# Five node projections rebuilt as chains, and multiplications of zeros on TensorE ahead of four of them

### Which function is being tuned?

```python
def _layernorm(x, axis=-1, eps=1e-05):
    m = jnp.mean(x, axis=axis, keepdims=True)
    v = jnp.var(x, axis=axis, keepdims=True)
    return (x - m) / jnp.sqrt(v + eps)

def tag_layer(x, rows, cols, vals, W, b, k, activation):      # L0, three layers
    fstack = [x]
    for _ in range(k):
        fstack.append(segment_sum(fstack[-1][cols] * vals[:, None], rows, N))
    h = jnp.concatenate(fstack, axis=-1) @ W.T + b
    ...
def _rgcn_layer(x, edge_index, edge_type, W, root, bias):      # L1, two layers, relu between
    h = jnp.einsum('nd,rdf->rnf', x, W)
    agg = jax.ops.segment_sum(h[edge_type, src], dst, num_segments=x.shape[0])
    return agg + x @ root + bias
def _hypergraph_conv(x, node_idx, edge_idx, D_inv, B_inv, W, b):   # L2, two layers, relu between
    xt = x @ W
    e = B_inv[:, None] * jax.ops.segment_sum(xt[node_idx], edge_idx, ...)
    return D_inv[:, None] * jax.ops.segment_sum(e[edge_idx], node_idx, ...) + b
def _mpnn_layer(h, efeat, src, dst, W_msg, b_msg, W_app, b_app):   # L3, two layers
    m = jax.nn.relu(jnp.concatenate([h[src], efeat], axis=-1) @ W_msg + b_msg)
    agg = jax.ops.segment_sum(m, dst, num_segments=h.shape[0])
    return jax.nn.relu(jnp.concatenate([h, agg], axis=-1) @ W_app + b_app) + h

x = _layernorm(x + L0(x)); x = _layernorm(x + L1(x)); x = _layernorm(x + L2(x)); x = _layernorm(x + L3(x))
```

### What was edited?

- `project` takes a chain of (name, input, weights) and sends group k+1's transposes ahead of group k's products. Transposes and products alternate between bank regions (`turns_at`, `products_at`), ScalarE's copies between the two halves of `xT`. `app1` and `mpnn2` form one chain of ten groups.
- `project_beside_counts` sends the next group's transposes after two products of the present one.
- `keep_busy(n, bank)` multiplies zeros (bf16, 128 rows, 512 columns) into a bank that nothing uses, n times: 40 ahead of `rgcn1` and `hyper1`, 16 ahead of `hyper2`, 48 ahead of `mpnn1`.
- The layer norm's last multiplication, the relus and the copies of sums are cut into five groups, each of which signals `proj_in`.
- The residual adds of L0, L1 and L3 are made earlier, on `part`, `r64` and `h64`, and the bias of the second hypergraph layer is added to `x` earlier.
- The tables of L3 and the output are stored in five pieces, each as its group is ready.

```diff
+CHAINED = {"hyper1": (4, 0), "hyper2": (0, 0), "mpnn1": (4, 0), "app1": (4, 0), "mpnn2": (4, NG), "app2": (4, 0)}
+READY = {name: k * NG for k, name in enumerate(n for n in PROJ if n != "mpnn2")}
+def turns_at(name, g):
+    base, pos = CHAINED[name]
+    return (base + 4 * ((pos + g) % 2)) % 8 * BANK
+def products_at(name, g):
+    return turns_at(name, g) + 2 * BANK
...
 # SyncE
-                    sp.wait_ge(table_made, g + 1)
-                    sp.dma_start(tables[n].rearrange("(p b) d -> p (b d)", p=P), t64.rearrange("p b d -> p (b d)"))\
-                        .then_inc(table_stored, 16)
+                    for k in range(NG):
+                        sp.wait_ge(product_out, PROJ["mpnn1" if g == 2 else "mpnn2"]["index"] * NG + k + 1)
+                        sp.dma_start(rows_out[:, k * GB:(k + 1) * GB, :], t64[:, k * GB:(k + 1) * GB, :])\
+                            .then_inc(table_stored, 16)
...
 # TensorE
-            def project(name, inputs, weights):
...
+            def keep_busy(n, bank):
+                for _ in range(n):
+                    nc.tensor.matmul(ps[:, bank * BANK:(bank + 1) * BANK], zeros[:, 0:P], zeros[:, :], start=True,
+                                     stop=True, skip_group_check=True)
+            def project(chain, after_sums=False):
+                steps = [(name, of, w, g) for name, of, w in chain for g in range(NG)]
+                m0 = PROJ[chain[0][0]]["index"] * NG
+                def turn(k):
+                    name, of, _, g = steps[k]
+                    if name == "mpnn2":
+                        pe.wait_ge(product_out, m0 + g + 1)
+                    else:
+                        pe.wait_ge(proj_in, READY[name] + (NG if after_sums and g else g + 1))
+                    if k >= 2:
+                        pe.wait_ge(turned_sb, m0 + k - 1)
+                    ... transposes of group k into turns_at(name, g) ...
+                    last.then_inc(turned, 1)
+                turn(0)
+                for k, (name, _, w, g) in enumerate(steps):
+                    if k + 1 < len(steps):
+                        turn(k + 1)
+                    pe.wait_ge(turned_sb, m0 + k + 1)
+                    if k >= 2:
+                        pe.wait_ge(product_out, m0 + k - 1)
+                    ... products of group k into products_at(name, g), from xT[0:F, k % 2, ...] ...
+                    last.then_inc(product, 1)
...
             dense_pass(5, agg)
+            keep_busy(40, 7)
             project_relational(x)
...
             run_pass(7)
-            project("hyper1", [x], [w_hyp[0][:, :]])
+            keep_busy(40, 7)
+            project([("hyper1", x, w_hyp[0][:, :])])
...
             hyper_pass(9)
-            project("hyper2", [h64], [w_hyp[1][:, :]])
+            keep_busy(16, 2)
+            project([("hyper2", h64, w_hyp[1][:, :])])
...
             hyper_pass(11)
-            project("mpnn1", [x], [flat(w_node[0])])
+            keep_busy(48, 2)
+            project([("mpnn1", x, flat(w_node[0]))])
             pe.wait_ge(product_out, NG * 5)
             run_pass(12)
-            project("app1", [agg], [w_appa[0][:, :]])
-            project("mpnn2", [h64], [flat(w_node[1])])
+            project([("app1", agg, w_appa[0][:, :]), ("mpnn2", h64, flat(w_node[1]))], after_sums=True)
...
 # VectorE
-            def layernorm(z, n):
+            def layernorm(z, n, done):
...
-                step(v.tensor_tensor(x[:, :, :], z, wide_of(rstd[:, :]), ALU.mult))
+                for b in groups():
+                    v.tensor_tensor(x[:, b, :], z[:, b, :], rstd[:, b].unsqueeze(2).to_broadcast([P, GB, F]), ALU.mult)\
+                        .then_inc(done, 1)
...
+            step(v.tensor_tensor(part[:, :, 0:F], part[:, :, 0:F], x[:, :, :], ALU.add))
             take_chunks()
...
-            step(v.tensor_tensor(h64[:, :, :], h64[:, :, :], x[:, :, :], ALU.add))
-            layernorm(h64[:, :, :], 1)
-            signal(proj_in)
+            layernorm(h64, 1, proj_in)
```

More of the change, by code:

```diff
@@ L429, in gnn_kernel @@
         std_made = sem("std_made")
+        out_made = sem("out_made")
         out_stored = sem("out_stored")
@@ L586, in _ @@
                 if PASSES[n].get("attr"):
-                    sp.wait_ge(table_made, g + 1)
-                    sp.dma_start(tables[n].rearrange("(p b) d -> p (b d)", p=P), t64.rearrange("p b d -> p (b d)"))\
-                        .then_inc(table_stored, 16)
+                    rows_out = tables[n].rearrange("(p b) d -> p b d", p=P)
+                    for k in range(NG):
+                        sp.wait_ge(product_out, PROJ["mpnn1" if g == 2 else "mpnn2"]["index"] * NG + k + 1)
+                        sp.dma_start(rows_out[:, k * GB:(k + 1) * GB, :], t64[:, k * GB:(k + 1) * GB, :])\
+                            .then_inc(table_stored, 16)
                     with sp.Fori(0, ITERS) as i:
@@ L595, in _ @@
                                 .then_inc(att_loaded[s], 16)
-            sp.wait_ge(table_made, len(GATHERS) + 1)
-            sp.dma_start(out[0:FULLB * P, :].rearrange("(b p) f -> p b f", p=P), x[:, 0:FULLB, :]).then_inc(out_stored, 16)
+            for k in range(NG):
+                sp.wait_ge(out_made, k + 1)
+                b0, b1 = k * GB, min((k + 1) * GB, FULLB)
+                sp.dma_start(out[b0 * P:b1 * P, :].rearrange("(b p) f -> p b f", p=P), x[:, b0:b1, :]).then_inc(out_stored, 16)
             sp.dma_start(out[FULLB * P:NODES, :], x[0:LASTN, FULLB, :]).then_inc(out_stored, 16)
-            sp.wait_ge(out_stored, 32)
+            sp.wait_ge(out_stored, 16 * (NG + 1))
         @block.gpsimd
@@ L655, in _ @@
                 else:
-                    pool.wait_ge(table_stored, 16 * (g - 1))
+                    pool.wait_ge(table_stored, 16 * NG * (g - 1))
                 rows = index_of(PASSES[n])
@@ L989, in run_pass @@
                 close_pass()
-            def project(name, inputs, weights):
[L992 to L1009, removed]
-                    for b in range(GB):
[L1011 to L1015, removed]
@@ new lines, in keep_busy @@
+            def keep_busy(n, bank):
[13 more added lines that the diff above has]
+                        pe.wait_ge(turned_sb, m0 + k - 1)
+                    c0 = turns_at(name, g)
+                    for b in range(GB):
+                        last = nc.tensor.transpose(ps[0:F, c0 + b * P:c0 + (b + 1) * P], of[:, g * GB + b, 0:F], ident[:, :])
+                    last.then_inc(turned, 1)
[6 more added lines that the diff above has]
+                        pe.wait_ge(product_out, m0 + k - 1)
+                    c0 = products_at(name, g)
+                    for b in range(GB):
+                        last = nc.tensor.matmul(ps[:, c0 + b * HID:c0 + (b + 1) * HID], xT[0:F, k % 2, b * P:(b + 1) * P], w,
+                                                start=True, stop=True, skip_group_check=True)
@@ L1023, in turn @@
                     t = q["tr0"] + g
+                    pe.wait_ge(proj_in, READY["rgcn1"] + g + 1)
                     if t:
@@ L1029, in turn @@
                     last.then_inc(turned, 1)
-                pe.wait_ge(proj_in, q["index"] + 1)
                 turn(0)
@@ L1053, in project_beside_counts, with turn @@
                 q = PROJ["rgcn2"]
[L1054 to L1058, removed]
+                m0 = q["index"] * NG
+                def turn(g):
+                    pe.wait_ge(proj_in, READY["rgcn2"] + g + 1)
+                    pe.wait_ge(product_out, m0 + max(g - 1, 0))
                     for b in range(GB):
@@ L1062, in project_beside_counts @@
                     last.then_inc(turned, 1)
-                    pe.wait_ge(turned_sb, t + 1)
+                turn(0)
+                for g in range(NG):
+                    pe.wait_ge(turned_sb, m0 + g + 1)
                     for b in range(GB):
+                        if b == 2 and g + 1 < NG:
+                            turn(g + 1)
                         u = g * GB + b
@@ L1069, in project_beside_counts @@
                                          skip_group_check=True).then_inc(rel_made, 1)
+                    if g + 1 < NG:
+                        pe.wait_ge(turned_sb, m0 + g + 2)
                     for b in range(GB):
@@ L1101, in _ @@
             hyper_pass(11)
-            project("mpnn1", [x], [flat(w_node[0])])
+            keep_busy(48, 2)
+            project([("mpnn1", x, flat(w_node[0]))])
             pe.wait_ge(product_out, NG * 5)
             run_pass(12)
-            project("app1", [agg], [w_appa[0][:, :]])
-            project("mpnn2", [h64], [flat(w_node[1])])
+            project([("app1", agg, w_appa[0][:, :]), ("mpnn2", h64, flat(w_node[1]))], after_sums=True)
             pe.wait_ge(product_out, NG * 7)
             run_pass(13)
-            project("app2", [agg], [w_appa[1][:, :]])
+            project([("app2", agg, w_appa[1][:, :])], after_sums=True)
         @block.scalar
@@ L1201, in turn_out @@
             def turn_out(name):
```

(71 more changed lines are left out.)

### What does the profiler show before the change?

The page is one execution under the profiler, slowest core; times in us unless marked ns, Lnnn a source line. Parts: engine busy times, 40 slices in busy tenths (PEclk is TensorE's granted clock), DMA queues, the critical chain, the costliest instruction groups (busy, mean ns, idle before and its releaser), DMA issues.

```text
span 4852.2 us, 72971 instructions
## 1 busy us (share of the span) xinstructions
PE 3712.5 (77%) x19714; PEld 2940.2 (61%) x19715; DVE 1438.6 (30%) x4770; ACT 1110.2 (23%) x2169; POOL 2438.3 (50%) x2482
## 2 busy tenths in 40 slices
PE   5500088899999899777777557879997999889996
PEld 4500066688496599555554445654556888778885
DVE  8500088740000100444442433431233222122222
ACT  3200036500000000013452663007441111111111
POOL 0777788777000000177771756740004777557774
PEclk8555589999999899655555555558895555555555
DMA  3300025559878888312233332136562222222222
GB/s 139 72 2 2 2 84 196 171 181 295 278 243 266 317 288 284 116 40 61 70 81 84 91 83 61 26 54 224 194 226 44 52 52 52 32 53 52 52 52 30
DMA packets 439576, 570.54 MB, mean 118 GB/s; under 512 B 262443, under 2 KB 286652, under 8 KB 433820
## 3 DMA queue, kind: packets, MB, share of 16 engines
q1 hardware_dynamic: 358588, 472.40, 30.9%
q0 software_dynamic: 79712, 82.19, 9.2%
q10 hardware_dynamic: 1152, 14.48, 0.7%
HBM read 440.99 MB, written 127.84 MB: 117 GB/s over the span
## 4 chain that ended last, share of the span: by engine, by line
PE 37%; POOL 36%; issue 13%; ACT 5%; DMA 4%; DVE 4%; ACTq 1%; POOLq 0%; SPq 0%; DVEq 0%
POOL arena L663 29%; PE ps L797 11%; POOL records_p L621 8%; PE ps L873 6%; PE ps L759 6%; PE ps L821 5%; DMA arena<-adj 2%; PE ps L1013 2%; ACT arena L1187 1%; PE ps L922 1%; ACT ps L1191 1%; PE ps L1067 1%; PE ps L1040 1%; DVE arena L1354 1%; DMA arena<-table,arena 1%
## 5 line engine op out<-in xcount | busy, mean ns | idle before, releaser
L663 POOL DMA_INDIRECT arena<-table,arena x1664 | 1580.2, 950 | 1082.5 <-DMA table<-arena 532.1
L902 PE MATMUL ps<-arena 128*128 128x64 f32 x3328 | 790.2, 426 | 234.3 <-ACT arena L1234 111.5
L902 PEld LDWEIGHTS ps<-arena 128*128 128x128 f32 x3328 | 733.1, 329 | 317.9 <-issue 306.1
L759 PE MATMUL ps<-arena 128*128 128x256 f32 x1456 | 343.4, 393 | 465.7 <-DVE arena L1543 417.8
L759 PEld LDWEIGHTS ps<-arena 128*128 128x128 f32 x1456 | 279.4, 196 | 530.7 <-issue 493.1
L797 PE MATMUL ps<-arena 128*128 x5000 | 573.0, 278 | 22.2 <-DMA arena<-adj 22.1
L797 PEld LDWEIGHTS ps<-arena 128*128 128x128 f32 x5000 | 569.6, 194 | 26.5 <-DMA arena<-adj 16.0
L642 POOL DMA_INDIRECT records_d<-arena,slot_d x391 | 464.3, 1187 | 121.2 <-issue 118.0
L621 POOL DMA_INDIRECT records_p<-arena,slot_p x391 | 379.5, 971 | 233.2 <-issue 123.1
L652 POOL DMA_DIRECT2D table<-arena x10 | 5.5, 551 | 919.6 <-DVE arena L1673 832.7
L922 PE MATMUL ps<-arena 128*128 128x256 bf16 x728 | 285.3, 392 | 182.3 <-ACT ps L1191 106.3
(11 more groups left out here) (273 smaller groups left out, 3703.9 us busy)
## 6 DMA issues: line engine op xcount, KB each, us to landing
arena<-adj SPq DMA_DIRECT2D x750, 320.0 KB, 3.5
adj<-arena SPq DMA_DIRECT2D x25, 1600.0 KB
arena<-cnt_s SPq DMA_DIRECT2D x50, 800.0 KB, 4.4
arena<-cnt_d SPq DMA_DIRECT2D x50, 800.0 KB, 4.4
arena<-table,arena POOLq DMA_INDIRECT x1664
arena<-records_d SPq DMA_DIRECT2D x104, 256.0 KB, 3.1
records_d<-arena SPq DMA_DIRECT2D x16, 884.0 KB, 13.1
arena<-records_d ACTq DMA_DIRECT2D x8, 1768.0 KB, 9.8
```

Of the source, the lines that this page charges most:

```text
L663: nc.gpsimd.indirect_dma_start(out=msg_ring[:, s, j * F:(j + 1) * F], out_offset=None, in_=tables[n], in_offset=bass.IndirectOffsetOnAxis( ...
L759: last = nc.tensor.matmul(ps[:, bass.ds(cols[j], SB)], to_f[s][:, j, :], from_f[s][:, j, :], start=False, stop=False, skip_group_check=True)
L902: last = nc.tensor.matmul(ps[:, bass.ds(c, d)], sel_ring[:, s, j, :], rhs, start=False, stop=False, skip_group_check=True)
```

### What were the times without the change?

| | before |
|---|---|
| median of 3 runs | 4856.44 us |
| profiled execution | 4854.06 us, span 4852.2 us |
| TensorE busy, granted clock over the span | 3712.5 us (77%), 0.669 of full speed |
| VectorE / ScalarE / GpSimd busy | 1438.6 / 1110.2 / 2438.3 us |
| chain that ended last, shares | PE 37%, POOL 36%, issue 13%, ACT 5%, DMA 4%, DVE 4% |

### Faster or slower?

The kernel now needs 1.7% less time.

The changed kernel takes 4772.97 us (median of 4 runs, 4771.78 to 4774.73) against 4855.95 us for the kernel before (4 runs): 83 us less, a ratio of 0.983 with a 95% interval of 0.981 to 0.985. The profiled execution has a span of 4771.9 us against 4852.2 us.

A forecast was written before the change was run, and what follows sets the result against it. Where the change acts, TensorE, VectorE and ScalarE take turns without overlap on the chain that ended last; passes between stay, bound by gathers or dense sums. 55 us without clock plus 23 us from it give 78 us: 4778 us, range 4748 to 4806.

The forecast's parts named there:

- clock term: Four projections behind zeros: 46 us if the upper clock lasted, 28 in rgcn1 and 6 per small one; half counted, 23 us.
- The part without the clock: Projections, norms, relus and stores between passes: chains and VectorE's shorter path gain 55 us without any clock effect.
- the wait for ScalarE's copy: Small projections: this wait and part of the pipeline's end go, 1.0 us for each of 30 groups, 30 us.
- The second relational projection: rgcn2: an estimated 1.5 us a group, 7 us in all.
- earlier adds, cut norms, relus and pieces: VectorE's path: four adds leave (7 us), four norms release groups early (6 us), relus, sums and piecewise stores (some 5 us).
- the fear of the 64 rows: Projections behind zeros: 64-row multiplications did not raise the clock in 59 us, so it may fall back; half of 46 counted.
- The way to the other side: Zeros never raise the clock and outlast norms, new waits use up the chains' gain: about 4867 us; slower 0.02.

### Why was the prediction right, and where its clock term was not?

The forecast was 78 us of gain from two sources, 55 us without any clock effect and 23 us from the clock. The kernel gained 83 us (4855.95 to 4772.97 us).

**The part without the clock: right.** With all four blocks of zeros taken out of the changed kernel, it still took 0.988 of the time of the kernel before, 60 us less. The seven stretches between the passes over the edges (the projections, from rgcn1 to app2, with the norms, relus and stores around them) account for 56 us of it, against a forecast of 55. These stretches lie one after the other on the chain that ended last, with TensorE, ScalarE and VectorE taking turns, so whatever leaves them comes out of the total; in the changed kernel the passes between them stayed within 1 us of what they were.

**Its terms.** The forecast took 1.0 us off each of 30 groups of a small projection, because the wait for ScalarE's copy goes: 30 us. In the kernel without zeros the time from one group to the next is 3.63 instead of 4.48 us, 0.85 us less: the 0.78 us of that wait and 0.07 us of the pipeline's end. The last group gains more, as its transposes are long done, and a projection of five groups took 18.5 instead of 23.2 us: about 28 us for the 30 groups. The second relational projection, rgcn2, took 62.4 instead of 69.3 us, against a forecast of 7 us. That leaves 21 us for earlier adds, cut norms, relus and pieces, where the forecast had 18. A shortened norm holds TensorE up for 10.93 instead of 14.18 us, 3.25 us less, as forecast; the other pieces were not undone one by one, so how the 21 us divide is not shown.

**The clock: right in total, wrong in how it was reached.** The forecast was that the zeros could lift the clock for all four projections they stand ahead of, 46 us (28 for the relational one, rgcn1, and 6 for each small one), and then counted half, 23 us, for fear that products from 64 rows cannot hold the upper level. In fact it was all or nothing for each projection. The three small ones, hyper1, hyper2 and mpnn1, ran wholly at the upper clock and took 7.7 us less each than without the zeros, 23 us together. rgcn1 gained nothing: 76.3 us with its 40 zeros and without them. That three of four gave just the half that was counted for another reason is luck. The forecast's step that failed is the fear of the 64 rows. What stopped rgcn1 was an idle gap of 2.28 us, in which the clock fell: its zeros begin at the upper clock, so 40 of them last only 8.6 us, while the norm needs 10.9 us until its first group is out. The two numbers stood in the forecast (9 us of zeros, 11 us of norm), but the gap was not priced. With 56 zeros in the place of 40, the gap is closed, rgcn1's products from 64 rows run at 1.00 for 32 us, to its end, its stretch falls by 27 us (the forecast had 28 for it), and the kernel takes 4747.5 us, 0.977 of the time before.

**The main cause.** Most of the gain, 56 to 60 of 83 us, is taken from the chain of waits between the passes: TensorE sends the next group's transposes while ScalarE copies, and VectorE has the first group ready 3.25 us earlier in a norm. Another 23 us is the upper clock in three small projections. The zeros need the rest of the change, while the rest gave its 56 us without them. Put alone into the kernel before, the zeros gave about 4 us (ratio 0.9992, 0.998 to 1.000), for its longer norms left TensorE idle for 3.06 us behind the zeros of hyper1 and 4.72 us behind those of mpnn1, and both projections ran at the lower clock. With the zeros and the short norms kept and only the look-ahead of the chain undone, the clock fell inside hyper1 and hyper2, and the kernel took 0.991 of the time before instead of 0.983.

The Trainium skill, page "TensorE: Matmul & The Clock Gate", section "HAM oscillation — how this bites in real kernels", describes waits between bursts of matmuls after which each burst starts at the lower clock; its waits are for transfers, those here for VectorE's norm. The traces agree: rgcn1 behind its gap of 2.28 us has transposes of 1.28 us, without the gap 0.71 us.

**The way to the other side**, zeros that never raise the clock and outlast the norms, did not come up: the clock rose within each block of zeros that began at the lower level, and in the changed kernel only hyper2 waited for its zeros at all, by about 1 us.

### What carries over to other kernels?

Filler work that is to keep TensorE's clock up must reach to the first real instruction: count it at the upper clock, by the longest time that the wait can take, and look at the duration of the first transposes behind it; a block of 40 that ended 2.28 us too early was worth nothing here, and 16 more took 27 us off its stretch. Shorten the wait and close the gaps within the work behind it first, since filler alone bought next to nothing in front of a longer wait and gappy groups. Where engines take turns on the chain that ended last, sending the next group's first step ahead of this group's last one gains about the whole wait for the engine between them.

### What did the hardware show beyond what I had expected?

- The upper clock was kept by work that did not reach it. The products of rgcn1 (64 rows, 512 columns, f32) ran 58 us at 0.50 with TensorE busy for 57.4 us and never raised the clock; reached at 1.00, the same products held it for 32 us. The chains of app1 and mpnn2 stayed at 0.50 for 38 us at 95% busy, while those of hyper1, hyper2 and mpnn1 held 1.00. The zeros (128 rows, 512 columns, bf16) raised it within each block that began at 0.50 (means of 0.83 and 0.87 over the zeros ahead of hyper1 and mpnn1, 1.00 behind them).
- An idle time of 2.28 us ahead of rgcn1, 3.06 us ahead of hyper1 and 4.72 us ahead of mpnn1 (the last two with the zeros alone) each went with a clock that was down by the first products; behind 0.65 and 0.67 us ahead of hyper1 and mpnn1 of the changed kernel it stayed up.
- Being busy by the profile was not enough to hold it either. The 50 turning-back matmuls (f32, 64 columns each, a weight load each) sit back to back, yet after pass 11 of the changed kernel they took 9.0 us where the kernel before needed 5.8 us; the clock had fallen among them:

```profile
3597.00:3600.00 3.00, 3.00 (x24) 3.00 (x25) 0.00 (x0) 0.00 (x0) 0.00 (x0) 0.83 0.03 5
3600.00:3603.00 3.00, 3.00 (x16) 3.00 (x16) 0.00 (x0) 0.00 (x0) 0.00 (x0) 0.50 0.00 0
```

- Groups with gaps (2.82 us each, TensorE busy for 71 to 74% of the time) held the upper clock in mpnn1 of one kernel and in hyper2 of another, and lost it in hyper1 and hyper2 of the kernel without the look-ahead. Whether it holds at such a share was not settled here; the chained groups, at about 90% and more, held it in all seven projections that began at 1.00.
